# A 6 KB-per-partition cast on ScalarE moved behind a small gather's two copies and their transpose

## The edit

On ScalarE, `natural(2)` and `table(2)` are put in front of the cast of `R` and of the wait for `s_x`; they stood behind it. No instruction is added, removed or altered, and the other engines' programs are the same.

```diff
@@ -942,10 +942,10 @@
             table(1)
             first(4)
             across(0)
+            natural(2)
+            table(2)
             act.wait_ge(s_x, 16)
             nc.scalar.copy(m["Xop"][0][:, :, 0:64], m["R"][:]).then_inc(s_xh, 1)
-            natural(2)
-            table(2)
             act.wait_ge(s_ones, 1)
```

## The program it belongs to

```python
msg = x[src]
agg = jax.ops.segment_sum(msg, dst, num_segments=n_nodes)
cnt = jax.ops.segment_sum(ones, dst, num_segments=n_nodes)
mean = agg / jnp.maximum(cnt, 1.0)
return mean @ W_l.T + b_l + x @ W_r.T        # twice, relu between
...
m = jnp.concatenate([x[dst_f], x[src_f], ea_f], axis=1) @ W.T + b
agg = jax.ops.segment_sum(m, dst_f, num_segments=n)
return jax.nn.relu(agg)                      # three times, batch norm between
...
x = _layernorm(x + _L0_gnn_ref(x, ...))
x = _layernorm(x + _L1_gnn_ref(x, ...))
```

## Baseline

| | |
|---|---|
| time, median of 3 | 1147.16 us (1146.19 to 1148.06) |
| profiled execution, its own time | 1146.19 us |
| profiled execution, span | 1142.3 us |
| granted TensorE clock, mean over the span | 0.934 of full speed |
| TensorE (PE) busy | 972.0 us, 85% |
| VectorE (DVE) busy | 718.5 us, 63% |
| ScalarE (ACT) busy | 391.3 us, 34% |
| GpSimd (POOL) busy | 131.4 us, 12% |

### One profiled run, no edit

How to read it: one execution, slowest core, us unless ns; L and a number is a source line. 1 busy time by engine, 2 the same in 40 slices (tenths; PEclk the granted TensorE clock), 3 DMA queues, 4 the chain that set the end, 5 groups by cost and what they waited for, 6 DMA issues and landing times. The chain is left out here.

```text
span 1142.3 us, 19166 instructions
## 1 busy us (share of the span) xinstructions
PE 972.0 (85%) x7566; PEld 582.0 (51%) x7566; DVE 718.5 (63%) x1328; ACT 391.3 (34%) x750; POOL 131.4 (12%) x150
## 2 busy tenths in 40 slices
PE   0358778877878678999999999998999998999993
PEld 0357667876778664545555444444334444444441
DVE  5997899999999934523344755454555554334434
ACT  1675687878876711100000011013310105200000
POOL 4211214243332220000000000000000000000001
PEclk9878978989888888999999999998999998999997
DMA  6433556555546348945675237745036745047740
GB/s 166 90 129 130 190 177 200 194 185 184 179 148 199 136 157 315 365 198 220 272 303 228 110 128 283 284 161 226 15 127 263 286 185 225 19 158 280 284 169 22
DMA packets 63699, 216.75 MB, mean 190 GB/s; under 512 B 28320, under 2 KB 41627, under 8 KB 50067
## 3 DMA queue, kind: packets, MB, share of 16 engines
q1 hardware_dynamic: 55588, 164.52, 40.3%
q0 software_dynamic: 8016, 50.95, 12.4%
HBM read 170.69 MB, written 44.74 MB: 189 GB/s over the span
## 5 line engine op out<-in xcount | busy, mean ns | idle before, releaser
L1382 PE MATMUL PM<-Aring,Xop 128*128 128x512 fp8e4 (+1 forms) x1960 | 399.4, 364 | 0.0
L1382 PEld LDWEIGHTS PM<-Aring,Xop 128*128 128x128 f16 x1960 | 181.5, 98 | 218.2 <-issue 18.1
L821 PE MATMUL PW<-Aring 128*128 128x52 fp8e4 (+3 forms) x2151 | 120.7, 220 | 66.2 <-ACT F L889 63.9
L1907 ACT ACTIVATE F<-PH,bag 64x512 f32<-64x512 f32 (+1 forms) x39 | 25.5, 658 | 372.6 <-PE PH L1601 372.5
L821 PEld LDWEIGHTS PW<-Aring 128*128 128x128 fp8e4 x2151 | 114.9, 105 | 70.1 <-ACT F L889 66.3
L1382 PE MATMUL PM<-Ares,Xop 128*128 128x512 fp8e4 x588 | 136.8, 387 | 2.7 <-ACT Xop L1946 1.2
L1740 DVE TENSOR_SCALAR S<-PM 128x256 f32<-128x256 f32 (+1 forms) x75 | 31.3, 417 | 114.2 <-PE PM L1382 96.7
L1382 PEld LDWEIGHTS PM<-Ares,Xop 128*128 128x128 f16 x588 | 56.0, 99 | 70.8 <-issue 8.2
L1531 POOL DMA_DIRECT2D out<-dd x12 | 9.0, 754 | 703.9 <-DVE dd L1702 703.9
L889 ACT ACTIVATE F<-PW 128x392 uint16<-128x392 f32 x196 | 84.6, 514 | 10.9 <-PE PW L821 9.6
L679 DVE TENSOR_TENSOR Aring<-Ares 128x4096 uint16<-128x4096 uint16 x31 | 70.7, 2281 | 6.6 <-PE PW L821 6.2
(11 more groups left out here) (158 smaller groups left out, 1228.9 us busy)
## 6 DMA issues: line engine op xcount, KB each, us to landing
Aring<-adj SPq DMA_DIRECT2D x72, 1568.0 KB, 9.7
adj<-Aring POOLq DMA_DIRECT2D x12, 1568.0 KB, 6.2
adj<-Xop POOLq DMA_DIRECT2D x12, 1568.0 KB, 6.1
Ares<-adj SPq DMA_DIRECT2D x6, 1568.0 KB, 21.5
rc<-ea_sum SPq DMA_DIRECT2D x36, 128.0 KB, 5.5
Aring<-adj SPq DMA_DIRECT2D x4, 784.0 KB, 4.3
rc<-rc_d SPq DMA_DIRECT2D x12, 256.0 KB, 9.9
eaf<-in_erow SPq DMA_DIRECT2D x60, 51.0 KB, 2.0
```

The costliest lines, as they stand in the source:

```text
L821: last = nc.tensor.matmul(PW[begun % RING][:, c:c + 52 * (z - y)].rearrange("p (d v b) -> p d v b", d=z - y, b=2), lo[:, h % 2, i, :].bitc ...
L1382: last = nc.tensor.matmul(o, x[:, h, :], rhs, start=h == 0, stop=h == NT - 1)
L1907: nc.scalar.activation(F[0:64, c:c + w], PH[b % 2][0:64, 0:w], ACT.Relu, bias=t["bag"][:, 4 + conv:5 + conv]).then_inc(s_hr, 1)
```

## Measured

The kernel now needs 0.6% more time.

| | before | changed |
|---|---|---|
| time, median of 5 | 1146.91 us (1145.85 to 1148.06) | 1153.56 us (1153.15 to 1153.74) |
| profiled execution, its own time | 1146.19 us | 1155.08 us |
| profiled execution, span | 1142.3 us | 1151.4 us |
| VectorE busy | 718.5 us | 718.9 us |
| ScalarE busy | 391.3 us | 391.3 us |

The changed kernel is slower: its time is 1.006 of the time before (95% interval 1.0048 to 1.0073), or 6.65 us more. VectorE and ScalarE have no more work than before; TensorE was busy for 973.9 us in the profiled execution, against 972.0 before. The profiled execution of the changed kernel was 1.5 us above the median of its timed ones, so its span says a little too much about the change.

What follows compares the result with a forecast made beforehand. VectorE was taken to bound the building stage; its +7.9 us, with a few tenths perhaps absorbed, gave 1147.16 + 7.6 = 1154.8 us, 8 times in 10 between 1151.0 and 1157.5, with 0.91 for slower.

Steps and rivals of the forecast that it cites:

- That the delay goes through to the end of the stage: Building stage: VectorE waits only about 5 us from 130 to 345 us, so an early delay should reach the end.
- That the 6.02 us wait for TensorE is not slack: VectorE's wait before 102.33 us: TensorE was itself held by results stemming from VectorE, so the wait was expected to move along.
- The prediction's strongest counter-case: VectorE's waits of 6.0, 2.8 and 1.7 us absorb the delay, leaving about 1147.3 us; chance 0.06 for within 0.2%.
- That what was moved ahead gains nothing: ScalarE's `table(2)` still ends at 40.38 us, and VectorE reads its result only in `digits(2)`, after `large(1)`: no gain.
- The size: At L745 VectorE waits for the cast until about 43.1 instead of starting at 35.2 us: +7.9 us on VectorE.
- the gather's landing: Before the cast on ScalarE: the third gather lands at 38.63 us, whatever ScalarE does, and is now waited for first.
- the work put ahead of the cast: On ScalarE after the third gather: two copies, transpose and copy back last until 40.38 us; cast starts at about 40.3.
- TensorE's clock in the passes: TensorE's clock, shifted by idle time, may give or take two or three us.

## Review

### Why the prediction was right

**Main cause.** ScalarE runs its instructions in order, and the change put a wait for a gather that lands at 38 us in front of a cast that VectorE needs at 35 us. VectorE stood still for 7.69 us before L745, the subtraction that takes what the cast left over, and because VectorE bounds the building stage, the stage ended 7.12 us later and the kernel took 6.65 us more. That it is this wait, and not the order of ScalarE in itself, is shown by moving L745 behind other work of VectorE, with ScalarE's changed order kept: no idle time before L745, and 1147.34 us, against 1146.81 for the kernel before the change in the same runs. The same move with ScalarE's old order took 1146.25 us, so the move is worth nothing by itself.

**That the delay goes through to the end of the stage.** The prediction said so, since VectorE hardly waits after L745. The trace of the changed kernel has it nearly rigid: +7.27 us at the second half-tile's operands, +7.20 at 102 us, +7.12 at the last unpackings at 413 us, all in an execution that had been 0.51 us early before. Carrying out L745 three times in the old order delayed VectorE by 6.9 us of work instead, and the stage ended 6.9 us later (6.6 with the late start of that execution taken out) and the kernel took 1153.79 us, against 1146.81 before. It was not rigid in every run: with the gather issued 3.64 us earlier, L745 was 5.46 us late and the stage's end only 4.09.

**That the 6.02 us wait for TensorE is not slack.** The prediction's strongest counter-case was that this wait, and smaller ones of 2.8 and 1.7 us, would absorb the delay. They did not: the long one measured 5.92 us in the changed kernel and 5.90 us with L745 carried out three times. Where it comes from stands in the timelines of ScalarE and of TensorE in the kernel before:

```profile
85.77 1.96 ACT L864 COPY Ares<-Ares 128x2048 uint16<-128x2048 uint16 x1 [3.08 <-DVE Ares L650]
...
90.93 0.26 ACT L908 COPY Ares<-PX 128x128 f32<-128x128 f32 x1
```

```profile
91.33 8.28 PE L796 MATMUL PX<-Aring,Xop 128*128 128x256 fp8e4 x49 [6.84 <-ACT Ares L908]
99.45 2.72 PE L821 MATMUL PW<-Aring 128*128 128x156 fp8e4 x64
```

ScalarE waited for VectorE's small tables (L650), TensorE then waited 6.84 us for a copy that ScalarE reached only behind that work, and VectorE waited for TensorE. A wait at the end of such a ring moves with the ring. It did so within 0.1 us in these two runs; it shrank by 1 us, to 5.05 and 5.08 us, with the gather issued earlier and with the cast placed between the small copies and the copy back.

The prediction left out the longest wait of VectorE in the stage, 14.62 us in front of the last unpackings, which could have absorbed all of the delay. It was 14.61 us in the changed kernel, so it moved along too; that this term stood at nothing was right, but no reason had been given for it.

**That what was moved ahead gains nothing.** So it came out: the copy back ended at 39.68 us instead of 40.38, and VectorE first read its result at 56.64 us, where it had done so at 49.38 before.

**The size.** Summed was 43.1 - 35.2 = +7.9 us, and 7.69 us was the wait measured. At the last unpacking 7.12 us were left of the delay in the trace, or 7.63 with the early start of that execution taken out. The time moved by 6.65 us (5.5 to 8.4 by its interval, 0.0048 and 0.0073 of 1146.91), where 7.6 were predicted: that is 0.95 us of the 1.2 us between the predicted 1154.8 and the measured 1153.56 us. The wait and the delay at the end of the stage lie within that interval, so no run shows where, or whether, the missing 0.5 to 1 us was made up. The other 0.25 us is the median before, 1147.16 in the first set of runs and 1146.91 in the larger one.

**What the wait is made of.** In the prediction's sum the gather's landing was the larger term and the work put ahead of the cast (two copies, the transpose and the copy back) the smaller, and the runs agree. With the cast placed between the small copies and the copy back, 1.15 us of the path from landing to L745 went, and VectorE still waited 7.41 us. With the gather issued 3.64 us earlier, it landed 1.80 us earlier, L745 started 1.80 us earlier, and the kernel took 1149.29 us against 1147.92 before the change in the same runs. That time fell by more than the 1.80 us explain; the rest is open.

The Trainium skill's page "PSUM — Partial Sum Buffer", section "Engine vs sequencer instructions", says that the queues of ScalarE, VectorE and GpSimd are strict FIFO. This case's traces agree: the cast could start at 31.65 us in the kernel before, so its input was there, and with the change it started only at 39.58, right behind the last of the instructions put ahead of it.

**TensorE's clock in the passes.** The prediction allowed two or three us for it either way, and it moved single executions by a little more. In the view by stretches the third number from the end of a line is the granted clock (1.00 is full speed); the kernel before, then the changed one:

```profile
440.00:450.00 10.00, 7.92 (x16) 3.50 (x16) 2.41 (x8) 0.69 (x1) 0.00 (x0) 0.66 0.61 241
450.00:460.00 10.00, 10.00 (x43) 5.18 (x43) 6.90 (x20) 2.68 (x4) 0.00 (x0) 1.00 1.01 429
```

```profile
447.00:457.00 10.00, 7.30 (x14) 3.21 (x14) 1.94 (x6) 0.69 (x1) 0.00 (x0) 0.59 0.65 220
457.00:467.00 10.00, 10.00 (x28) 4.58 (x27) 4.99 (x16) 1.38 (x2) 0.00 (x0) 0.72 1.01 426
```

In both, TensorE idles for about 4 us (3.76 and 4.27) after some 438 and 445 us, and then runs at the lower of its two levels, 1.2 instead of 2.4 GHz. It came back to 1.00 before 450 us in the kernel before, and only within the next stretch in the changed one. The timeline of TensorE in the changed kernel shows the fall and the return, at the same operation:

```profile
442.17 1.12 PE L1585 MATMUL PH<-S,wl 128*128 128x512 f32 x2
...
449.70 2.05 PE L1585 MATMUL PH<-S,wl 128*128 128x512 f32 x2 [4.27 <-issue]
...
455.55 1.92 PE L1585 MATMUL PH<-S,wl 128*128 128x512 f32 x2
...
464.90 1.02 PE L1585 MATMUL PH<-S,wl 128*128 128x512 f32 x2
```

The changed execution lost another 3.5 us there, its distance growing from 7.1 to 10.6 us; 0.5 of it is the longer idle time, and the rest the longer stretch at the lower level. It gained 1.6 of them back near 840 us, where the kernel before had its own low stretch (49 matmuls in 11.62 us against 10.75). I read this as scatter and not as the change: both kernels have such stretches, and the same kernel's times, those of the kernel before, ran from 1142.98 to 1151.29 us in the runs beside the experiments. No run varied the clock by itself.

### What to carry to other kernels

An instruction moved ahead on an in-order engine brings its wait along, and that wait then stands before everything behind it; so ask of each such move when its input arrives, and when the next consumer of what it displaces needs it. Here 1.07 us of copies (0.41, 0.29 and 0.37) moved forward brought a wait of 6.68 us in front of a cast needed within 4 us. And before a later wait of the bounding engine is counted as slack, ask whether what ends it hangs on that engine itself: here waits of 6.02 and 14.62 us took up only 0.1 us of a delay of 7 us.

### What the runs showed of the hardware

The gather that ScalarE waits for, 128 KB in 1 KB pieces (128 partitions), took 9.4 us from issue to landing in the changed kernel and 9.6 in the kernel before, though the 16 such gathers in the trace of the kernel before took 2.9 us at least and 3.7 in the median. Issued 3.64 us earlier, it took 11.3 us, so half of the earlier issue was lost again; that is one execution, and the gather issued at the usual time took 9.4 to 10.5 us in the others. It was not alone in being slow: the gather of other data (`in_dst`) that GpSimd issued right behind it took 9.4 us too in the kernel before, while from 28 to 38 us only 34 GB/s were moved. What the landing waits for was not tried. The Trainium skill's page "DMA: Bandwidth & Descriptors", section "Anatomy of one DMA — SWDGE (gpsimd) path", puts a transfer issued from GpSimd at about 2.0 us plus its bytes over 436 GB/s, which would be an estimate of 2.3 us for this one; the quickest of these gathers came near it with 2.9 us, this one took about four times the estimate, and the measurement decides.
